# Attention with Walsh-turned values that carry their denominators, maxima split on GpSimd, later projections, and layer norms by quarters

**Trace summary.** How to read it: one execution, slowest core, us unless ns; L and a number is a source line. 1 busy time by engine, 2 the same in 40 slices (tenths; PEclk the granted TensorE clock), 3 DMA queues, 4 the chain that set the end, 5 groups by cost and what they waited for, 6 DMA issues and landing times. The chain is left out here.

```text
span 687.0 us, 15648 instructions
## 1 busy us (share of the span) xinstructions
PE 546.6 (80%) x5111; PEld 350.9 (51%) x5111; DVE 468.1 (68%) x970; ACT 453.8 (66%) x984; POOL 153.5 (22%) x159
## 2 busy tenths in 40 slices
PE   4505779999999999999999992739703867897996
PEld 2304345556566656566565641718602545665674
DVE  0897586877677777777778724675696687946354
ACT  1767776788887788888778773617632435664563
POOL 0403052433332223333123040310105002100000
PEclk9957999999999999999999996568955998999999
DMA  8000843544443553443553101000014211100000
GB/s 135 0 0 12 216 99 93 141 118 118 101 125 99 139 136 96 114 116 99 133 139 111 30 3 24 5 0 1 1 32 97 61 34 35 25 10 11 13 11 15
DMA packets 62934, 47.19 MB, mean 69 GB/s; under 512 B 28391, under 2 KB 56498, under 8 KB 62770
## 3 DMA queue, kind: packets, MB, share of 16 engines
q1 hardware_dynamic: 61642, 46.20, 27.2%
q10 hardware_dynamic: 1256, 0.53, 0.4%
HBM read 30.59 MB, written 15.72 MB: 67 GB/s over the span
## 5 line engine op out<-in xcount | busy, mean ns | idle before, releaser
L933 DVE TENSOR_REDUCE NM<-PS 128x2 f32<-128x510 f32 x256 | 169.2, 684 | 75.7 <-PE PS L710 73.8
L848 ACT ACTIVATE EX<-PS 128x512 f32<-128x512 f32 x256 | 148.3, 593 | 49.1 <-PE PS L719 46.7
L710 PE MATMUL PS<-KS,QS 96*128 96x255 bf16 x512 | 98.2, 273 | 3.4 <-DVE NM L933 3.0
L719 PE MATMUL PS<-QS,KS 99*128 99x256 bf16 x512 | 99.1, 276 | 1.9 <-ACT EX L848 0.8
L734 PE MATMUL PS<-EX,ones 128*32 128x256 f32 (+1 forms) x1024 | 69.5, 389 | 0.0
L719 PEld LDWEIGHTS PS<-QS,KS 99*128 99x128 bf16 x512 | 37.9, 97 | 60.8 <-issue 35.8
L734 PE MATMUL PS<-EX,V 128*32 128x256 f32 (+1 forms) x1024 | 68.7, 385 | 0.0
L710 PEld LDWEIGHTS PS<-KS,QS 96*128 96x128 bf16 x512 | 47.9, 98 | 15.7 <-DVE NM L933 8.3
L1032 POOL TENSOR_TENSOR O<-AH 128x256 f32<-128x256 f32 x32 | 23.3, 729 | 141.8 <-DVE AH L954 141.7
L558 POOL TENSOR_TENSOR QR<-QR,QP 128x512 f32<-128x512 f32 x28 | 32.5, 1162 | 92.2 <-ACT QR L808 91.9
L734 PEld LDWEIGHTS PS<-EX,V 128*32 128x32 f32 (+1 forms) x1024 | 27.2, 109 | 23.8 <-issue 12.4
(11 more groups left out here) (300 smaller groups left out, 1102.5 us busy)
## 6 DMA issues: line engine op xcount, KB each, us to landing
parts_scratch<-QP SPq DMA_DIRECT2D x32, 384.0 KB, 3.0
QS<-parts_scratch SPq DMA_DIRECT2D x32, 192.0 KB, 3.2
KS<-parts_scratch SPq DMA_DIRECT2D x32, 192.0 KB, 3.4
QS<-parts_scratch SPq DMA_DIRECT2D x32, 128.0 KB, 3.1
KS<-parts_scratch SPq DMA_DIRECT2D x32, 128.0 KB, 3.2
QS<-parts_scratch SPq DMA_DIRECT2D x32, 64.0 KB, 3.1
KS<-parts_scratch SPq DMA_DIRECT2D x32, 64.0 KB, 3.0
WF<-k SPq DMA_DIRECT2D x2, 657.0 KB, 6.9
```

Of the source, the lines that this page charges most:

```text
L710: mm = nc.tensor.matmul(PS[:, s % 2, NTP * j:NTP * j + NT], QS[t.p][0:STACK, s, TP * j:TP * j + TP], KS[t.p][0:STACK, s, 0:NT], start=True ...
L719: mm = nc.tensor.matmul(PS[:, 2 + s % 2, NTP * j:NTP * j + NTP], KS[t.p][:, ORDER[s], TP * j:TP * j + TP], QS[t.p][:, ORDER[s], :], start= ...
L848: nc.scalar.activation(EX[s // 4 % 2][:, s % 4].rearrange("p j t -> p (j t)"), PS[:, 2 + s % 2, :], ACT.Exp).then_inc(exps_ready, 1)
L933: nc.vector.tensor_reduce(NM[:, s, :], PS[:, s % 2, :].rearrange("p (j k) -> p j k", j=2)[:, :, 0:NT], AX.X, ALU.max, negate=True).then_in ...
```

**Starting point.**

| | before |
|---|---|
| time, median of 3 runs | 691.77 us (688.43 to 693.93) |
| profiled execution, its own time | 688.82 us |
| span of its profile | 687.0 us |
| PE (TensorE) busy | 546.6 us, 80% of the span |
| DVE (VectorE) busy | 468.1 us, 68% |
| ACT (ScalarE) busy | 453.8 us, 66% |
| POOL (GpSimd) busy | 153.5 us, 22% |
| mean granted TensorE clock | 0.901 of full speed |

**Computes.**

```python
def _L0_attn_ref(x, Wq, Wkv, Wout, bout, Wg, bg, lq1, lk1, lq2, lk2, ln_gamma, ln_beta):
    ...
    q = q.reshape(b, n, 2 * H, DH).transpose(0, 2, 1, 3) * scale
    k = k.reshape(b, n, 2 * H, DH).transpose(0, 2, 1, 3)
    v = v.reshape(b, n, H, 2 * DH).transpose(0, 2, 1, 3)
    dots = jnp.einsum('bhid,bhjd->bhij', q, k)
    attn = jax.nn.softmax(dots, axis=-1)
    ...
    attn = attn.reshape(b, H, 2, n, n)
    attn = attn[:, :, 0] - lam * attn[:, :, 1]
    out = jnp.einsum('bhij,bhjd->bhid', attn, v)
    mu = jnp.mean(out, axis=-1, keepdims=True)
    var = jnp.var(out, axis=-1, keepdims=True)
    out = (out - mu) * jax.lax.rsqrt(var + LN_EPS) * ln_gamma + ln_beta
    out = out * (1.0 - LAMBDA_INIT)
    out = out.transpose(0, 2, 1, 3).reshape(b, n, H * 2 * DH)
    gates = x @ Wg + bg
    out = out * jax.nn.sigmoid(gates)
    return out @ Wout + bout
...
h = _L0_tok_ref(x)
h = h + _L0_attn_ref(_layernorm(h, axis=-1), ...)
h = h + _L0_ffn_ref(_layernorm(h, axis=-1), ...)
h = h + _L1_attn_ref(_layernorm(h, axis=-1), ...)
h = h + _L1_ffn_ref(_layernorm(h, axis=-1), ...)
```

**Patch.** The value weights are turned in the front by a Walsh transform (five rounds of sums and differences on VectorE) in place of being centred. Its first component is zero after the head norm's centring, so its column in the values is set to ones: one product of the exponentials with 32 columns then gives 31 Walsh components and the denominator, and the products with a block of ones go. A shuffle on VectorE spreads the denominator over its 32 partitions (`spread_sums`), inverses and scaling go by pairs of 512 columns, the weighting of the second maps moves to GpSimd, and a matmul (`expand_heads`) turns the heads back before the norm is applied. The splitting of the maxima moves from VectorE to GpSimd, ahead of the differences of the projections; projections are made three signals ahead, not two, and in later slots, with their DMAs reordered. The layer norms of the routing block and of the second attention interleave their phases by quarters, and one load goes ahead of one write.

```diff
+    walsh = np.ones((1, 1))
+    while len(walsh) < VH:
+        walsh = np.block([[walsh, walsh], [walsh, -walsh]])
+    walsh[:, 0] = 0
+    average = np.kron(np.eye(128 // VH), np.full((VH, VH), 1.0 / VH ** 2) * (np.arange(VH) > 0)[:, None]).astype(np.float32)
+    expand = np.kron(np.eye(128 // VH), walsh.T / VH).astype(np.float32)
...
-                                                       in1=heads, op0=ALU.mult, op1=ALU.add).then_inc(values_centered, 1)
+                        vec.wait_ge(weights_in, 64)
+                        for r in range(5):
+                            step = VH >> (r + 1)
+                            src, dst = ((WV[:], WF[:, 512:768]), (WF[:, 512:768], WV[:]))[r % 2]
+                            src = src.rearrange("p (a s b) -> p s a b", s=2, b=step)
+                            dst = dst.rearrange("p (a s b) -> p s a b", s=2, b=step)
+                            after(vec, values_turned, 2 * r)
+                            nc.vector.tensor_tensor(dst[:, 0], src[:, 0], src[:, 1], ALU.add).then_inc(values_turned, 1)
+                            nc.vector.tensor_tensor(dst[:, 1], src[:, 0], src[:, 1], ALU.subtract).then_inc(values_turned, 1)
...
-            SLOT = {"turn second half": 1, "queries": 2, "keys": 1, "values": 6, "variances": 10, "turn first half": 10,
-                    "output": 15, "inverse 2": 0, "queries copied": 3, "keys copied": 2, "inverse 3": 3, "second half copied": 1,
-                    "values copied": 6, "squares": 8, "inverse 0": 7, "rstd": 10, "first half copied": 11,
-                    "inverse 1": 12, "scale 2": 2, "queries second": 5, "keys second": 4, "scale 3": 6,
-                    "split first half": 8, "scale 0": 9, "head norm": 11, "scale 1": 14, "residual": 15}
+            SLOT = {"turn second half": 2, "keys": 4, "queries": 7, "values": 14, "variances": 10, "expansion": 12, "turn first half": 11,
+                    "output": 15, "second half copied": 3, "keys copied": 5, "queries copied": 8, "keys second": 12, "queries second": 14,
+                    "values copied": 15, "inverse 1": 4, "squares": 9, "rstd": 11, "inverse 0": 13, "first half copied": 12,
+                    "spread 1": 2, "scale 1": 5, "spread 0": 10, "head norm": 13, "scale 0": 15, "residual": 0}
...
-                with eng.Fori(0, B // 2 - 2) as i:
-                    step(Signal(i, 2), True, True, True)
-                    step(Signal(i, 3), True, True, True)
-                step(Signal(0, B - 2), False, True, True)
-                step(Signal(0, B - 1), False, False, True)
+                step(Signal(0, 0), True, True, True, False)
+                step(Signal(0, 1), True, True, True, True)
+                with eng.Fori(0, B // 2 - 3) as i:
+                    step(Signal(i, 2), True, True, True, True)
+                    step(Signal(i, 3), True, True, True, True)
+                step(Signal(0, B - 4), True, True, True, True)
+                step(Signal(0, B - 3), False, True, True, True)
+                step(Signal(0, B - 2), False, False, True, True)
+                step(Signal(0, B - 1), False, False, False, True)
                 epilogue()
 
...
+            def split_max(eng, ops, chain, t, g, passed):
+
+                after(eng, max_turned, t.n * 2 + (g - 1))
+                wait_apart(eng, maxes_taken, t.n * 16 + HALF * (g + 1), passed)
+                nm = NM[:, HALF * g:HALF * g + HALF].rearrange("p h j -> p j h")
+                part = NP[:, g]
+                chain.at = t.n * 3
+                chain.link(ops.tensor_copy(part[:, :, 0, :], nm))
+                chain.step(ops.tensor_tensor(NR[g][:], nm, part[:, :, 0, :], ALU.subtract))
+                wait_apart(eng, chain.sem, chain.at, passed)
+                chain.link(ops.tensor_copy(part[:, :, 1, :], NR[g][:]))
+                ops.tensor_tensor(part[:, :, 2, :], NR[g][:], part[:, :, 1, :], ALU.subtract).then_inc(max_parts[g], 1)
...
-                def step(b, front, nxt, tail):
+                    park(Signal(0, 2))
+
+                def step(b, front, stacks, nxt, tail):
+                    if nxt and not (isinstance(b.n, int) and b.n == 0):
+                        stack(b.next(1), 1)
                     max_rows(b, 1)
-                    if front:
-                        park(b.next(2))
+                    if stacks:
                         stack(b.next(2), 0)
                     if nxt:
                         max_rows(b.next(1), 0)
                     if front:
-                        stack(b.next(2), 1)
+                        park(b.next(3))
...
-                    after(pe, max_copied, t.n * 2 - 2)
+                    after(pe, max_copied, max(1, t.n * 2 - 4) if isinstance(t.n, int) and t.n >= 2 else t.n * 2 - 4)
                     after(pe, q_taken, t.n)
...
 
-                    after(pe, h_updated, t.n - 3)
+                    after(pe, h_updated, t.n - 4)
                     after(pe, k_taken, t.n)
...
+                    first = isinstance(t.n, int) and t.n == 0
+                    if (g == 0) == first:
+                        pe.wait_ge((q_taken, v_copied)[g == 0], (3, 1)[g == 0])
+                    elif g == 0:
+                        pe.wait_ge(q_taken, upto(t.n + 3))
+                    else:
                         pe.wait_ge(v_copied, t.n + 1)
-                    else:
-                        pe.wait_ge(max_copied, t.n * 2 + 1)
-                    wait_apart(pe, max_parts, t.n * 2 + (g + 1), pe_passed)
+                    wait_apart(pe, max_parts[g], t.n + 1, pe_passed)
                     for j in range(2):
...
+                def expand_heads(t):
+
+                    pe.wait_ge(act_chain2, t.n + 1)
+                    for g in range(2):
+                        mm = nc.tensor.matmul(PS[:, 6, NTP * g:NTP * g + NTP], expand[:], O[:, g, :], start=True, stop=True)
+                    mm.then_inc(expanded, 1)
...
-                def values(t, q, piece):
-
-                    half, j = divmod(piece, 2)
-                    if piece == 0:
-                        pe.wait_ge(exps_ready, t.n * 16 + (4 * q + 4))
-                        if q == 0:
-                            pe.wait_ge(v_copied, t.n + 1)
-                        after(pe, quad_scaled, t.n * 4 + (q - 1))
-                    rows = TP if j == 0 else LAST
-                    for c in range(4):
-                        head = 4 * (q // 2) + c
-                        w = V[t.p][0:rows, j, VH * head:VH * head + VH] if half == 0 else ones[0:rows, :]
-                        mm = nc.tensor.matmul(PS[32 * c:32 * c + 32, 4 + q % 2, NTP * half:NTP * half + NTP], w, EX[q % 2][0:rows, c, j, :], start=(j == 0), stop=(j == 1))
-                    if piece == 3:
-                        mm.then_inc(quad_done, 1)
+                def values(t, q):
+
+                    pe.wait_ge(exps_ready, t.n * 16 + (4 * q + 4))
+                    if q == 0:
+                        pe.wait_ge(v_copied, t.n + 1)
+                    if q % 2 == 0:
+                        after(pe, pair_scaled, t.n * 2 + (q // 2 - 1))
+                    for j, rows in enumerate((TP, LAST)):
+                        for c in range(4):
+                            head = 4 * (q // 2) + c
+                            mm = nc.tensor.matmul(PS[32 * c:32 * c + 32, 4 + q // 2, NTP * (q % 2):NTP * (q % 2) + NTP],
+                                                  V[t.p][0:rows, j, VH * head:VH * head + VH], EX[q % 2][0:rows, c, j, :], start=(j == 0), stop=(j == 1))
+                    mm.then_inc(quad_done, 1)
 
                 def prologue():
...
-                def inverse(t, q):
-                    act.wait_ge(quad_done, t.n * 4 + (q + 1))
-                    after(act, quad_scaled, t.n * 4 + (q - 1))
-                    chain2.at = t.n * 4 + q
-                    chain2.link(nc.scalar.activation(IN[q % 2][:], PS[:, 4 + q % 2, NTP:2 * NTP], ACT.Ln))
-                    nc.scalar.activation(IN[q % 2][:], IN[q % 2][:], ACT.Exp, scale=-1.0).then_inc(inv_ready, 1)
+                def inverse(t, g):
+                    act.wait_ge(sums_spread, t.n * 2 + (g + 1))
+                    chain2.at = t.n * 2 + g
+                    chain2.link(nc.scalar.activation(IN[g][:], IN[g][:], ACT.Ln))
...
-                    nc.scalar.activation(V[t.p][:].rearrange("p j f -> p (j f)"), PS[:, 7, :], ACT.Copy).then_inc(v_copied, 1)
+                    heads = [a.rearrange("p (h v) -> p h v", v=VH)[:, :, 1:VH] for a in (V[t.p][:].rearrange("p j f -> p (j f)"), PS[:, 7, :])]
+                    nc.scalar.activation(heads[0], heads[1], ACT.Copy).then_inc(v_copied, 1)
...
-                    vec.wait_ge(heads_out, t.n * 2 + 2)
+                    vec.wait_ge(expanded, t.n + 1)
                     vec.wait_ge(hrstd_ready, t.n + 1)
-                    nc.vector.scalar_tensor_tensor(out=Y[:], in0=O[:], scalar=GB[:, 2:3], in1=RS[:], op0=ALU.mult, op1=ALU.mult).then_inc(head_normed, 1)
```

(150 more changed lines are left out.)

120 lines of the change are left out of this document (44 added, 76 removed).

**Predicted.** The prediction took TensorE to bound the attention, with ScalarE and VectorE close. It summed 691.8 - 33 (attention) + 2.5 (front and tail) to about 661 us, range 643 to 682, with chance 0.88 of faster by over 1%.

**Effect.** New time over old: 0.9755, so faster.

The changed kernel takes 675.84 us (median of 4 runs, 675.52 to 679.03) where the kernel before, in the same comparison, takes 692.80 us (688.43 to 693.93). The ratio is 0.9755, 95% interval 0.9726 to 0.9784: 17 us faster, about half of the 31 us that were forecast, and inside the range. The two profiled executions took 675.52 and 688.82 us, so the traces show 13.3 us of it.

What follows compares the result with a forecast made beforehand.

Steps and rivals of the forecast that it cites:

- In the attention TensorE sets the pace: Attention, window 200 to 300 us: TensorE busy 99.8 us, ScalarE 82.4, VectorE 75.6, GpSimd 28.8; 20.0 us per signal.
- TensorE loses 4.3 us and gains 1.0: 20.0 to 16.7 us: Attention, per signal: products with the ones go (4.3 us), the expansion comes (1.0 us); TensorE's share falls to about 16.7.
- The four runs with the ones: Attention, per signal: four runs of 16 TensorE instructions with the ones, claimed to cost 1.07 us each.
- The products that spread the heads back: Attention: the expansion on TensorE, shaped like the variance product, 5.1 us for five signals, 1.0 us each.
- About 1.2 us of stalls: 17.9 us per signal: Attention: stalls from two PSUM banks per kind of map and work bunched in some slots; ScalarE about 15.6, VectorE near 14.5.
- Over 16 signals the attention gains about 33 us: Whole attention: about 33 us gained over 16 signals, the last few with less overlap.
- The front and the tail cost 2 to 3 us: Walsh rounds in the front and the last signal's longer tail: a cost of 2 to 3 us.
- The norms move the end by under 1 us: End of the kernel: norms by quarters move it by under 1 us.
- The way to the other side: GpSimd's maxima split, four dependent operations per half, holds TensorE 1.3 us more each: 20.5 us per signal, about 703 us.

**Why the prediction was right in direction and range, and too large in size.**

**The main cause of the outcome.** Two things held a step of the attention at 20.4 us, and the change takes both away. One is TensorE's work; the other is a ring of waits: projections two signals ahead, their split into parts, the write to DRAM, six DMA issues for the stack, and behind them on the same queue the rows of maxima that slot 0 of the next step needs. With the products with the ones taken out of the kernel before and nothing else changed, TensorE was idle 17.4 of 100 us, and the step stayed at 20.43 us (before 20.38). Made 1.5 us longer in that same kernel, the ring took the step to 21.5 us and more, with every engine but GpSimd less busy than before. And with projections three signals ahead and everything else of the change, but the products of the values done twice, TensorE was busy 98.6 of 100 us and the step was 20.76 us. Only both together give 18.73 us. In the changed kernel the rows that slot 0 needs are issued 0.03 us behind the end of their copy, in the kernel before 1.8 us, behind the stack's issues; it is now the other half, which slot 8 needs, that stands behind them for 1.4 to 1.8 us, and TensorE waits 1.3 of 100 us for it. Which part of the change lifted the ring (the third signal ahead, the order of the DMAs or the new slots) no run separates.

**"In the attention TensorE sets the pace."** True, and incomplete. It was busy 99.8 of 100 us, and the conclusion that work taken from it is time won was drawn from that alone. The direction came out right, in part by luck, because the same change also lifts the second limit, which the prediction did not name: it treated the later projections and the DMAs' new order as worth nothing. The Trainium skill says on its page Perfetto Trace Analysis, section Identifying the Most-Contended Engine, to optimize the engine of highest occupancy first, and that for TensorE the busy share of matmuls is a poor measure of its headroom. By occupancy alone the products with the ones were the right target; here taking them out by themselves gave 690.3 us against 692.5, so a look at the next limit was needed.

**"TensorE loses 4.3 us and gains 1.0: 20.0 to 16.7 us."** The step was 20.38 us: counting 80 maxima in 100 us gave 20.0. TensorE's busy time per step went from 20.3 us (99.8 of 100, times 20.38) to 17.4 us (93.1 of 100, times 18.73), so 2.9 us less, not 3.3. The four runs with the ones were priced too high: with them alone taken out, the busy time per step fell by 3.5 us and not by 4.3, 0.87 us for each run in place of the 1.07 that its own length shows, and with the values' products doubled each further run cost 0.87 us, too. The products that spread the heads back took 1.1 us, priced at 1.0.

**"About 1.2 us of stalls: 17.9 us per signal."** The stalls were 1.3 us per step, as estimated; 0.6 us of them for the squares of the heads and 0.3 for the logarithm behind the variances. ScalarE's busy time per step was 16.2 us, forecast 15.6, and VectorE's 14.4, forecast 14.5. The step is 18.73 us, 0.83 above the forecast: 0.7 of it is TensorE's busy time above.

**"Over 16 signals the attention gains about 33 us."** Here the size went wrong. From the first exponential of step 0 to that of step 15 the trace gained 19.7 us; fifteen steps at the forecast 2.1 us each would have gained 31.5. One step took 27.3 us, because on GpSimd the split of the later weights (6.4 us) stood ahead of the maxima's split, TensorE idled 6.3 us, and the clock, which fell to half 2.3 us into that pause, stayed there for 10.2 us, 6.2 of them with TensorE at work again. With that split moved behind the last projections the kernel took 667.17 us, ratio 0.9638 against 0.9755: 8 us, the largest single part of the 14 us that were missing.

**"The front and the tail cost 2 to 3 us."** They cost 9.5 us: the first exponential came 6.9 us later, and from step 15 to the last residual it takes 2.6 us longer. Of the 6.9, 2.6 stand before the first maximum (the Walsh rounds and what else the front has more; not taken apart). Most of the rest, by the trace, is signal 2's projections and split, which now precede step 0; no run took them out. Moving two of ScalarE's instructions of it behind the first exponentials brought step 0 forward by 2.6 us and lengthened it by 2.7, so the wait only moved, to GpSimd.

**"The norms move the end by under 1 us."** The part behind the last residual was 3.1 us shorter in the two traces (263.9 to 260.8 us). It took 258.6 to 263.4 us in the five traces of kernels with the change and 263.9 to 267.3 in the five without it, so the gain is real and was priced too low. Its place can be read, too: the first products of the second attention, which wait for data that comes back from DRAM, began 96.4 to 97.7 us behind the last residual with the change and 102.4 to 103.6 without it. About 5 to 7 us were won up to there, and part of it was lost again behind. Whether the norms by quarters or the load that was moved won it, no run shows.

**The way to the other side,** GpSimd's chain ahead of the turns, was a real risk, but not in each step. In the steady step GpSimd's four operations take 0.8 us, and with the maxima split on VectorE the step was 19.43 us, 0.7 longer, and the kernel took 676.82 us. It struck once, through an in-order queue with other work in it.

**What to carry to other kernels.**

A saturated engine shows one limit, not the only one. Before pricing work taken from it, follow one step's ring through the DMAs: add up issue, landing and splits from one slot to the same slot of the next step, and compare with the step's length; here the two agreed within 0.3 us, and that was the warning. When a short, urgent operation moves to another engine, list what its in-order queue does once as well as in each step: here 6.4 us of rare work cost the kernel 8 us, its length and then the clock.

**What the runs showed of the hardware that was not expected.**

- Issuing is a cost of its own. Each DMA that fills a part of the stack holds SyncE's queue for about 0.58 us, six of them 3.7 us, and what is urgent waits behind them. The Trainium skill says on its first page, Trainium Kernel Development and Optimization, section Key Constraints, that issuing from several engines only saves the sequencer's issue time. The trace agrees that such a time exists; in the ring above it was 3.8 of 20.4 us. No run issued from a second engine.
- Two writes of 384 KB, issued 1.1 us apart, had both landed 4.15 us behind the first issue; issued 0.56 us apart, they landed no earlier.
- TensorE's granted clock fell from 1.00 to 0.50 when TensorE had been idle for 2.3 of 6.3 us, and stayed there for 10.2 us. At half clock a run of 16 products with the values took 1.94 us, not 1.07.
- On GpSimd a multiply by a scalar per partition (128 by 256) took 924 ns, longer than the addition of two tensors of that size, 725 ns. VectorE's shuffle of 128 by 512 took 732 ns, and its two-input multiply of that size 687 ns.
